# Normalised pooled values in PSUM, two value banks, and queries and keys in column halves: one change to an eight-core convolution-attention kernel

## Chip, cores and metric

The kernel runs on the 8 cores of one Trainium2 chip. Each core works on one image of four and finishes one half of its channels; the cores do not exchange data. The metric is the device time of the slowest core in microseconds, as the median of several runs. A core has TensorE (PE, matrix products), VectorE (DVE), ScalarE (ACT), GpSimd (POOL), SyncE (SP, which here issues every DMA) and 16 DMA engines. PSUM has eight banks of 128x512 float32; the kernel calls them `bank[0]` to `bank[7]`.

## What is computed

Two layers with residuals. The first normalises the image by groups, takes 3x3 average and maximum pools, projects them to queries, keys and values, and runs full attention over 4096 positions. The second normalises again, applies three depthwise convolutions of 3x3, 5x5 and 7x7, and mixes them with a learned gate. The change touches the first layer's pools and projections:

```python
x_avg = lax.reduce_window(x, 0.0, lax.add, (1, 1, 3, 3), (1, 1, 1, 1), pad) / 9.0
x_max = lax.reduce_window(x, -jnp.inf, lax.max, (1, 1, 3, 3), (1, 1, 1, 1), pad)
cat = jnp.concatenate([x_avg, x_max], axis=1)
catf = cat.reshape(b, 2 * c, n)
feat_b = jnp.einsum('oc,bcn->bon', wb, catf) + bb[None, :, None]
feat_c = jnp.einsum('oc,bcn->bon', wc, catf) + bc[None, :, None]
feat_d = jnp.einsum('oc,bcn->bon', wd, catf) + bd[None, :, None]
attn = jax.nn.softmax(jnp.einsum('bon,bom->bnm', feat_b, feat_c), axis=-1)
feat_e = jnp.einsum('bcn,bmn->bcm', feat_d, attn).reshape(b, c, h, w)
```

## The kernel before

Every engine has its own program, written out by hand in the order in which it runs, and engines wait for each other by counting semaphores. There is no scheduler.

**Pool and projection stage** (roughly 34 to 130 us). The 4096 positions are cut into `NCH` = 8 chunks of `CHUNK` = 512. For chunk q:

- POOL makes the sum pool (kind 0) in six steps (`pool_step`, steps 0 to 5, lines L354 to L369) and DVE makes the max pool (kind 1) in the same six steps. Step 0 (L354) and step 3 (L366) read two tensors from SBUF; the others of DVE read one from PSUM, since its scratch is `bank[5]`. The result goes into a slot of `ring`, which has four.
- ACT repairs the borders of the sums (`pad`, L882), then normalises: `normalise(kind, q)` (L895, two instructions) writes the float32 result back into the same slot of `ring`, in SBUF. `pool_high(kind, q)` (L904) rounds it to float16 (`cath`). DVE's `low_pool(kind, q)` (L510) subtracts that from the float32 value and so gives the float16 remainder (`catl`). "Split" means this pair of high and low parts.
- PE multiplies: `query_key_product(q)` (L1057, 12 products of 512 columns, 64 output rows) into bank 6 or 7, and `value_product(q)` (L1072, 48 products of 256 columns) into two banks, one per half h of the chunk. `valps` alternates between banks 0, 1 and banks 2, 3 until the last two chunks, so a value product has two chunks of room before it must wait for `value_low`.
- ACT and DVE split these too: `query_key_high` (L912 and L916) with `query_key_low` (L517), and `value_high(q, h)` (L922) with `value_low(q, h)` (L523).
- SP stores the parts of queries and keys into the rows of `bq` and `ck` that the scores use (L1264): six DMAs a chunk.

**Attention stage.** For block b = 0 to 127 PE makes scores (`scores(b)`, L1099) into one of the two double banks `score`, DVE takes the running maximum (`running_max(b)`, L531 to L541), ACT takes two exponentials (`exp_block(b)`, L930 and L933), POOL makes their low part (L317), SP transposes both by a DMA (L1284), and PE multiplies with the values (`values_of(b)`, L1115 to L1117). The first blocks are laced into the last two chunks of the stage before. The transposes stand on SP's queue behind all stores of queries and keys.

**Convolution stage** (from roughly 560 us): PE makes band products (L1205) whose pairs write partitions 0 to 63 and 64 to 127 of one bank.

The queue order around the change is the loop over q at the end of the DVE and ACT programs.

Of the kernel before, what the change touches and what calls it, by code (L numbers as in the profile page):

```python
# [33 lines left out]
P = 128  # L34
CT = C // P
# [47 lines left out]
def build(nc, x, wall, w7, wpw, wa1, wa2, cols, rows, consts, spread, out):  # L83
    ctx = ExitStack()
    with ctx:
# [42 lines left out]
        qk_scale = sb("qk_scale", [64, 1])  # L128
        qk_bias = sb("qk_bias", [64, 1])
# [175 lines left out]
        QK_ROWS = 16 * 6  # L305
# [65 lines left out]
        def pool(eng, op, kind, q, s_chain, s_high):  # L371
# [3 lines left out]
            if q >= RING:  # L375
                eng.wait_ge(s_high, q + 1 - RING)
# [6 lines left out]
        def valps(j, h):  # L383

            return bank[(2 * (1 - j % 2) if j < NCH - 2 else 0) + h]
# [14 lines left out]
        def _(dve):  # L400
# [42 lines left out]
            def product_scales(part):  # L443

                for i in range(part, part + 1):
# [6 lines left out]
                    q = slice(i * C8, (i + 1) * C8)  # L452
                    link(V.tensor_scalar(qk_scale[q], small[q, i:i + 1], small[q, 6 + i:7 + i],
                                         QK_TOP / (XS * WS), ALU.mult, ALU.mult))
                    link(V.tensor_scalar(qk_bias[q], col[q, BBC:BBC + 1], small[q, 6 + i:7 + i], QK_TOP,
                                         ALU.mult, ALU.mult))
# [47 lines left out]
            def low_pool(kind, q):  # L504
# [5 lines left out]
                V.tensor_tensor(catl[:, q % 2, ks, :], ring[:, kind, q % RING], cath[:, q % 2, ks, :],  # L510
# [145 lines left out]
            first = pool(dve, ALU.max, 1, 0, s_maxc, s_himax)  # L656
# [13 lines left out]
            for _ in pool(dve, ALU.max, 1, 1, s_maxc, s_himax):  # L670
                pass
            for i, _ in enumerate(pool(dve, ALU.max, 1, 2, s_maxc, s_himax)):
                if i == 0:
                    low_pool(0, 1)
                if i == 3:
                    low_pool(1, 1)

            for q in range(NCH):
                steps = pool(dve, ALU.max, 1, q + 3, s_maxc, s_himax) if q + 3 < NCH else iter(())
# [9 lines left out]
                next(steps, None)  # L689
                next(steps, None)  # L690
# [172 lines left out]
        def _(act):  # L863
# [21 lines left out]
            def normalise(kind, q):  # L885
# [508 lines left out]
```

## Time and profile before

| | |
|---|---|
| Median of 3 runs | 615.14 us (614.46 to 615.22) |
| Profiled execution, its own time | 614.91 us |
| Its span, slowest core (core 3) | 613.1 us |
| Spans of all cores | 609.4 to 613.1 us |
| PE / DVE / ACT / POOL busy over the span | 88% / 77% / 69% / 58% |
| Mean granted TensorE clock, by core | 0.964 to 0.975 |

Starts in the rows are microseconds from the start of the span. A busy share is an average over the whole kernel, so the pool and projection stage has to be read by itself. A granted clock of 1.00 means TensorE's upper level, 2.4 GHz, and 0.50 the lower, 1.2 GHz. Two instructions of one engine can overlap slightly in the trace, so the distance from start to start is what a queue pays, and that is a little under the printed duration.

### The profile page before, as it was taken

To read this page: it belongs to the slowest core of one execution; us is meant where nothing else is said; L and a number is where in the kernel's file an instruction comes from. 1 tells how busy PE (TensorE), PEld (TensorE's weight loads), DVE (VectorE), ACT (ScalarE), POOL (GpSimd) and SP (SyncE) were. 2 spreads that over 40 slices of the span, in tenths; PEclk is the share of its full clock that TensorE was granted. 3 is DMA by queue.
4 is the path that set the end of the run, shared out by engine and by line. 5 is a ranking of instruction groups with operands and counts; after the bars stand their busy time and mean duration, and the time that the engine had idled before them with its cause. 6 is when DMAs were issued, how large, how long until landed. Compare 5 with 4: busy or idle time off the path is not lost.

```text
span 613.1 us, 11445 instructions; the slowest of 8 cores (609.4 to 613.1 us)
## 1 busy us (share of the span) xinstructions
PE 537.4 (88%) x4280; PEld 413.5 (67%) x4280; DVE 472.7 (77%) x893; ACT 423.3 (69%) x546; POOL 354.0 (58%) x189
## 2 busy tenths in 40 slices
PE   1176879969999999999999999999999999954996
PEld 0144556646888778778878878878878887842554
DVE  4989999566766997897797697688678769757554
ACT  4575788767777777678678777768768877505463
POOL 2999992136766667566666666657766766500000
PEclk9998999998999999999999999999999999985899
DMA  8400000059999999999999989989999998944342
GB/s 244 160 1 10 18 22 22 25 114 138 187 168 162 159 171 183 164 172 182 165 166 184 186 157 184 198 146 172 199 167 166 185 179 160 174 63 113 98 144 84
DMA packets 291848, 85.78 MB, mean 140 GB/s; under 512 B 284624, under 2 KB 286672, under 8 KB 291792
## 3 DMA queue, kind: packets, MB, share of 16 engines
q1 hardware_dynamic: 291792, 85.04, 74.2%
q8 instruction: 34, 0.56, 0.4%
q14 instruction: 22, 0.18, 0.1%
HBM read 9.86 MB, written 5.77 MB: 25 GB/s over the span
## 4 chain that ended last, share of the span: by engine, by line
PE 58%; DVE 22%; issue 7%; ACT 5%; POOL 4%; DMA 3%; SPq 1%; DVEq 0%; POOLq 0%; ACTq 0%
PE bank L1115 15%; PE bank L1117 14%; PE bank L1116 14%; PE score L1099 7%; POOL pbuf L317 4%; DVE state L531 3%; DVE cat L510 3%; PE score L1205 2%; PE bank L1205 2%; PE bank L1057 2%; PE bank L1126 1%; DVE pbuf L818 1%; ACT padded L933 1%; DVE ring L565 1%; DVE score L354 1%
## 5 line engine op out<-in xcount | busy, mean ns | idle before, releaser
L317 POOL TENSOR_TENSOR pbuf<-padded,pbuf 128x1024 f16<-128x1024 f32 x128 | 272.4, 2129 | 164.2 <-ACT padded L933 163.5
L1115 PE MATMUL bank<-vh,cat 128*128 128x257 f16 x1024 | 282.0, 275 | 1.7 <-DVE state L557 0.6
L1117 PE MATMUL bank<-vh,cat 128*128 128x257 f16 x1024 | 279.9, 273 | 0.0
L1116 PE MATMUL bank<-vl,cat 128*128 128x256 f16 x1024 | 278.3, 272 | 0.0
L930 ACT ACTIVATE pbuf<-score,state,escale 128x1024 f16<-128x1024 f32 x128 | 154.2, 1204 | 103.0 <-DVE state L541 86.9
L531 DVE TENSOR_REDUCE state<-score 128x1 f32<-128x1024 f32 x128 | 156.2, 1221 | 70.6 <-PE score L1099 70.2
L933 ACT ACTIVATE padded<-score,state,escale 128x1024 f32<-128x1024 f32 x128 | 153.2, 1197 | 0.0
L1115 PEld LDWEIGHTS bank<-vh,cat 128*128 128x128 f16 x1024 | 99.2, 97 | 34.9 <-issue 11.4
L1116 PEld LDWEIGHTS bank<-vl,cat 128*128 128x128 f16 x1024 | 101.1, 99 | 23.1 <-issue 0.3
L1117 PEld LDWEIGHTS bank<-vh,cat 128*128 128x128 f16 x1024 | 98.7, 96 | 15.4
L1099 PE MATMUL score<-ck,bq 96*128 96x512 f16 x256 | 76.7, 381 | 6.9 <-ACT padded L933 6.9
L557 DVE SCALAR_TENSOR_TENSOR state<-state,bank 128x257 f32<-128x257 f32 x96 | 45.6, 475 | 8.0 <-PE bank L1117 7.5
L1057 PE MATMUL bank<-cat,wqk 128*64 128x512 f16 x96 | 26.4, 432 | 17.3 <-DVE cat L510 17.3
L1099 PEld LDWEIGHTS score<-ck,bq 96*128 96x128 f16 x256 | 24.5, 98 | 12.4 <-ACT padded L933 8.3
L1057 PEld LDWEIGHTS bank<-cat,wqk 128*64 128x64 f16 x96 | 11.1, 123 | 31.1 <-DVE cat L510 14.6
L534 DVE TENSOR_SCALAR state<-state,nescale 128x1 f32<-128x1 f32 x128 | 27.4, 214 | 4.5
L895 ACT ACTIVATE ring<-ring,gbias,gscale 128x512 f32<-128x512 f32 x32 | 24.2, 804 | 5.8 <-DVE ring L369 5.2
L510 DVE TENSOR_TENSOR cat<-ring,cat 128x1024 f16<-128x1024 f32 x16 | 27.6, 1752 | 0.2 <-ACT cat L904 0.2
L936 ACT ACTIVATE state<-state 128x1 f32<-128x1 f32 x96 | 27.7, 289 | 0.0
L1072 PE MATMUL bank<-wh,cat 128*128 128x256 f16 x160 | 27.3, 273 | 0.0
L565 DVE TENSOR_SCALAR ring<-state,rden 128x256 f32<-128x256 f32 x32 | 24.5, 765 | 1.1
L1205 PE MATMUL bank<-ring,pbuf 112*64 112x504 f16 (+3 forms) x168 | 21.2, 419 | 3.4 <-DVE pbuf L818 3.4
(203 smaller groups left out, 571.4 us busy)
## 6 DMA issues: line engine op xcount, KB each, us to landing
x<-x SPq DMA_DIRECT2D x8, 512.0 KB, 11.5
ring<-x1w SPq DMA_DIRECT2D x16, 224.0 KB, 3.1
cat<-pbuf SPq DMA_TRANSPOSE x128, 4.6
x1w<-x SPq DMA_DIRECT2D x8, 256.0 KB, 2.9
out<-ring SPq DMA_DIRECT2D x8, 256.0 KB, 2.1
x1w<-x SPq DMA_DIRECT2D x14, 96.0 KB, 2.9
wpws<-wpw SPq DMA_DIRECT2D x1, 768.0 KB, 10.8
pbuf<-uker SPq DMA_DIRECT2D x16, 42.9 KB
```

Source lines behind the costliest of these rows:

```text
L317: eng.tensor_tensor(pair[:, KB:2 * KB], full[:, b % FULL, :], pair[:, 0:KB], ALU.subtract).then_inc(s_done, 1)
L510: V.tensor_tensor(catl[:, q % 2, ks, :], ring[:, kind, q % RING], cath[:, q % 2, ks, :], ALU.subtract).then_inc(s_lodve, 1)
L531: V.tensor_reduce(peak[:, b:b + 1], scored(b)[:], X, ALU.max).then_inc(s_peak, 1)
L557: V.scalar_tensor_tensor(sums, sums, corr[:, b:b + 1], acc[b % 2][:, 0:C + 1], ALU.mult, ALU.add).then_inc(s_col, 1)
L930: A(split[b % SPLIT][:, 0:KB], scored(b)[:], ACT.Exp, bias=beta[:, b:b + 1], scale=escale[:])
L933: A(full[:, b % FULL, :], scored(b)[:], ACT.Exp, bias=beta[:, b:b + 1], scale=escale[:])\
L1057: ins = MM(qkps[j % 2][0:64, :], w, m, start=(i == 0), stop=(i == len(terms) - 1))
L1099: ins = MM(scored(b)[:, ts(i, CHUNK)], bq[0:96, ts(query_tile(b), P)], ck[0:96, ts(2 * kb + i, CHUNK)], start=True, stop=True)
L1115: MM(to[:, 0:C + 1], hi, vh[:, t, 0:C + 1], start=(j == 0), stop=False)
L1116: MM(to[:, 0:C], hi, vl[:, t, :], start=False, stop=False)
L1117: ins = MM(to[:, 0:C + 1], lo, vh[:, t, 0:C + 1], start=False, stop=(j == BT - 1))
L1205: ins = MM(out3[:, :, lo:hi], tmat[0:WP, u, q].rearrange("p m c -> p (m c)"), xp[0:WP, u, :, lo + d - 3:hi + d - 3], start=(i == 0), stop= ...
```

## The change

1. `normalise` writes into `score[0]` (banks 2 and 3) in place of the slot of `ring`, and `pool_high` and `low_pool` read from there. There is one such buffer for both kinds, so `normalise(kind, q)` now waits until the `low_pool` before it is done. A slot of `ring` is free as soon as it has been normalised.
2. Value products use banks 0 and 1 for all chunks, so chunk j waits for `value_low` of chunk j-1.
3. Queries and keys are made in two column halves of 256: the halves go to partitions 0 to 63 and 64 to 127 of the same 256 columns of the bank. 24 products of 256 columns replace 12 of 512; the scaling and the splits work on 128x256 in place of 64x512; SP issues 12 stores a chunk of half the size.
4. The loops of DVE and ACT over q are written in another order. Two constants of the scaling are set for both halves, which adds two chained DVE instructions to each `product_scales`.

```diff
-        qk32 = sb("qk32", [64, CHUNK])
-        qkh = sb("qkh", [64, 2, CHUNK], F16)
-        qkl = sb("qkl", [64, 2, CHUNK], F16)
+        qk32 = sb("qk32", [P, CHUNK // 2])
+        qkh = sb("qkh", [P, 2, CHUNK // 2], F16)
+        qkl = sb("qkl", [P, 2, CHUNK // 2], F16)
...
         def valps(j, h):
-            return bank[(2 * (1 - j % 2) if j < NCH - 2 else 0) + h]
+            return bank[h]
+
+        def normalised():
+            return score[0][:].rearrange("p (t n) -> p t n", t=CT)
...
-                V.tensor_tensor(catl[:, q % 2, ks, :], ring[:, kind, q % RING], cath[:, q % 2, ks, :],
+                V.tensor_tensor(catl[:, q % 2, ks, :], normalised(), cath[:, q % 2, ks, :],
                                 ALU.subtract).then_inc(s_lodve, 1)
...
+                if kind or q:
+                    act.wait_ge(s_lodve, 2 * q + kind)
                 for t in range(CT):
-                    ins = A(slot[:, t, :], slot[:, t, :], ACT.Identity,
+                    ins = A(normalised()[:, t, :], slot[:, t, :], ACT.Identity,
...
-                    ins = MM(qkps[j % 2][0:64, :], w, m, start=(i == 0), stop=(i == len(terms) - 1))
+                    for half in range(2):
+                        tokens = ts(half, CHUNK // 2)
+                        ins = MM(qkps[j % 2][ts(half, 64), 0:CHUNK // 2], w, m[:, tokens],
+                                 start=(i == 0), stop=(i == len(terms) - 1))
...
-                    if j >= 2:
-                        pe.wait_ge(s_vlo, 2 * (j - (2 if j < NCH - 2 else 1)) + h + 1)
+                    if j:
+                        pe.wait_ge(s_vlo, 2 * (j - 1) + h + 1)
...
-                        sp.dma_start(dst[ts(i, C8), ts(j, CHUNK)], part[ts(half, C8), j % 2, :])\
-                            .then_inc(s_qk[j % 2], 16)
+                        for u in range(2):
+                            sp.dma_start(dst[ts(i, C8), ts(2 * j + u, CHUNK // 2)], part[ts(2 * u + half, C8), j % 2, :])\
+                                .then_inc(s_qk[j % 2], 16)
```

The loops in which the order changes, DVE first and ACT after it:

```diff
             for q in range(NCH):
                 if q:
                     value_low(q - 1, 1)
-                next(steps, None)
                 if 1 < q + 1 < NCH:
                     low_pool(0, q + 1)
-                    low_pool(1, q + 1)
                 next(steps, None)
                 if q < NCH - 1:
                     query_key_low(q)
                 next(steps, None)
+                if q + 1 < NCH:
+                    low_pool(1, q + 1)
                 next(steps, None)
...
             for q in range(NCH):
+                if q:
+                    value_high(q - 1, 1)
+                if q == NCH - 1:
+                    exp_block(1)
+                if 1 < q + 1 < NCH:
+                    pool_high(0, q + 1)
                 if q < NCH - 1:
                     query_key_high(q)
-                if q == 0:
-                    normalise(1, 1)
-                    pool_high(1, 1)
-                ahead = q + 2 < NCH
-                if ahead:
-                    normalise(0, q + 2)
+                if q + 1 < NCH:
+                    normalise(1, q + 1)
+                    pool_high(1, q + 1)
                 if q == NCH - 2:
                     exp_block(0)
                 value_high(q, 0)
...
-                if ahead:
-                    normalise(1, q + 2)
-                if ahead:
-                    pool_high(0, q + 2)
-                    pool_high(1, q + 2)
-                value_high(q, 1)
+                if q + 2 < NCH:
+                    normalise(0, q + 2)
```

DVE's queue for one chunk before, from step 0 of the max pool to the end of the round (L510 is `low_pool`, L517 `query_key_low`, L523 `value_low`, the others are pool steps):

```order
80 L354 TENSOR_TENSOR score<-x 128x512
81 L510 TENSOR_TENSOR cat<-ring,cat 128x1024 x2
82 L358 TENSOR_TENSOR padded<-score,x 128x8x64
83 L517 TENSOR_TENSOR qkl<-qk,qkh 64x512
84 L363 TENSOR_TENSOR padded<-score,x 128x8x64
85 L366 TENSOR_TENSOR score<-padded 128x512
86 L368 TENSOR_TENSOR ring<-score,padded 128x512
87 L523 SCALAR_TENSOR_TENSOR vl<-bank,vh 128x512
88 L369 TENSOR_TENSOR ring<-score,padded 128x512
89 L523 SCALAR_TENSOR_TENSOR vl<-bank,vh 128x512
```

And DVE's queue for one chunk with the change (L515 is `low_pool`, L522 `query_key_low`, L528 `value_low`):

```order
84 L515 TENSOR_TENSOR cat<-score,cat 128x1024
85 L354 TENSOR_TENSOR score<-x 128x512
86 L522 TENSOR_TENSOR qkl<-qk,qkh 128x256
87 L358 TENSOR_TENSOR padded<-score,x 128x8x64
88 L515 TENSOR_TENSOR cat<-score,cat 128x1024
89 L363 TENSOR_TENSOR padded<-score,x 128x8x64
90 L366 TENSOR_TENSOR score<-padded 128x512
91 L528 SCALAR_TENSOR_TENSOR vl<-bank,vh 128x512
92 L368 TENSOR_TENSOR ring<-score,padded 128x512
93 L369 TENSOR_TENSOR ring<-score,padded 128x512
94 L528 SCALAR_TENSOR_TENSOR vl<-bank,vh 128x512
```

The two remainders, which stood side by side, are parted by two pool steps and the remainder of the queries and keys, and each reads PSUM (`score`).

ACT's queue for one chunk before (L912 and L916 are `query_key_high`, L882 `pad`, L895 `normalise`, L922 `value_high`, L904 `pool_high`):

```order
44 L912 ACTIVATE qk<-bank,qk_bias,qk_scale 64x512
45 L916 ACTIVATE qkh<-qk 64x512
46 L882 ACTIVATE ring<-ring,miss 128x8x2 x2
47 L895 ACTIVATE ring<-ring,gbias,gscale 128x512 x2
48 L922 ACTIVATE vh<-score 128x2x256
49 L895 ACTIVATE ring<-ring,gbias,gscale 128x512 x2
50 L904 ACTIVATE cat<-ring 128x1024 x2
51 L922 ACTIVATE vh<-score 128x2x256
```

And with the change (L917 and L921 are `query_key_high`, L885 `pad`, L900 `normalise`, L927 `value_high`, L909 `pool_high`):

```order
44 L927 ACTIVATE vh<-bank 128x2x256
45 L909 ACTIVATE cat<-score 128x1024
46 L917 ACTIVATE qk<-bank,qk_bias,qk_scale 128x256
47 L921 ACTIVATE qkh<-qk 128x256
48 L900 ACTIVATE score<-ring,gbias,gscale 128x512 x2
49 L909 ACTIVATE cat<-score 128x1024
50 L927 ACTIVATE vh<-bank 128x2x256
51 L885 ACTIVATE ring<-ring,miss 128x8x2 x2
52 L900 ACTIVATE score<-ring,gbias,gscale 128x512 x2
```

Before, both pools of chunk q+2 were normalised and rounded within round q. Now the sums of chunk q+2 are normalised at the end of round q, and the maxima of chunk q+1 are normalised only in round q, between the two remainders of DVE.

## Rows read from the trace of the kernel before

**Rows 1.** Busy time by stretch: engines, then granted clock, DMA share, GB/s.
```profile
58.30:71.90 13.60, 10.79 (x61) 6.64 (x61) 13.33 (x15) 11.62 (x17) 13.05 (x9) 0.80 0.05 14
71.90:82.60 10.70, 8.11 (x60) 5.85 (x60) 10.63 (x12) 7.73 (x12) 10.31 (x7) 1.00 0.08 21
100.90:109.00 8.10, 8.09 (x61) 5.88 (x62) 8.03 (x13) 7.29 (x15) 0.00 (x0) 1.00 0.09 24
...
150.00:200.00 50.00, 49.90 (x422) 40.78 (x420) 35.65 (x68) 39.16 (x47) 34.59 (x17) 1.00 0.94 172
```

**Rows 2.** Timeline of PE: start, duration, operation, idle before it and its releaser.
```profile
58.31 5.33 PE L1057 MATMUL bank<-cat,wqk 128*64 128x512 f16 x12 [5.12 <-DVE cat L510]
71.89 2.78 PE L1057 MATMUL bank<-cat,wqk 128*64 128x512 f16 x12 [2.79 <-DVE cat L510]
100.91 2.78 PE L1057 MATMUL bank<-cat,wqk 128*64 128x512 f16 x12 [0.45 <-DVE cat L510]
...
115.29 2.78 PE L1057 MATMUL bank<-cat,wqk 128*64 128x512 f16 x12 [0.39 <-DVE cat L510]
```

**Rows 3.** Timeline of DVE in the pool stage: the instructions that lengthen, and when.
```profile
54.48 1.58 DVE L366 TENSOR_TENSOR score<-padded 128x512 f32<-128x512 f32 x1
59.72 1.36 DVE L354 TENSOR_TENSOR score<-x 128x512 f32<-128x512 f32 x1
75.91 0.68 DVE L523 SCALAR_TENSOR_TENSOR vl<-bank,vh 128x512 f16<-128x512 f32 x1
...
77.70 0.69 DVE L354 TENSOR_TENSOR score<-x 128x512 f32<-128x512 f32 x1
78.30 4.28 DVE L510 TENSOR_TENSOR cat<-ring,cat 128x1024 f16<-128x1024 f32 x2
83.10 1.18 DVE L517 TENSOR_TENSOR qkl<-qk,qkh 64x512 f16<-64x512 f32 x1
84.92 1.08 DVE L366 TENSOR_TENSOR score<-padded 128x512 f32<-128x512 f32 x1
98.51 2.35 DVE L510 TENSOR_TENSOR cat<-ring,cat 128x1024 f16<-128x1024 f32 x2
101.38 0.68 DVE L517 TENSOR_TENSOR qkl<-qk,qkh 64x512 f16<-64x512 f32 x1
```

**Rows 4.** Timeline of POOL: its last pool step before the attention.
```profile
94.99 1.64 POOL L369 TENSOR_TENSOR ring<-pairs_col,padded 128x512 f32<-128x512 f32 x1
```

**Rows 5.** Timeline of ACT in one chunk.
```profile
95.16 0.77 ACT L912 ACTIVATE qk<-bank,qk_bias,qk_scale 64x512 f32<-64x512 f32 x1 [1.88 <-PE bank L1057]
95.97 0.63 ACT L916 ACTIVATE qkh<-qk 64x512 f16<-64x512 f32 x1
...
98.95 1.51 ACT L895 ACTIVATE ring<-ring,gbias,gscale 128x512 f32<-128x512 f32 x2
100.50 2.00 ACT L904 ACTIVATE cat<-ring 128x1024 f16<-128x1024 f32 x2
```

**Rows 6.** Timeline of PE in the convolution: products in column halves.
```profile
590.22 9.11 PE L1205 MATMUL bank<-ring,pbuf 112*64 112x512 f16 x84 [1.33 <-DVE pbuf L818]
```

**Rows 7.** Timeline of SP's queue at the end of the stage.
```profile
121.37 1.13 SPq L1264 DMA_DIRECT2D ck<-qkh x2
...
124.40 0.58 SPq L1264 DMA_DIRECT2D bq<-qkl x1
125.09 26.48 SPq L1284 DMA_TRANSPOSE cat<-pbuf x7
```

**Rows 8.** The page's DMA issues: the transposes, median us from issue to landing.
```profile
cat<-pbuf SPq DMA_TRANSPOSE x128, 4.6
```

**Rows 9.** Timeline of PE where the attention starts.
```profile
129.77 0.60 PE L1099 MATMUL score<-ck,bq 96*128 96x512 f16 x2 [2.25 <-ACT padded L933]
136.55 1.03 PE L1099 MATMUL score<-ck,bq 96*128 96x512 f16 x2 [3.52 <-ACT padded L933]
...
147.25 0.61 PE L1099 MATMUL score<-ck,bq 96*128 96x512 f16 x2 [1.14 <-ACT padded L933]
```

More of the change, by code:

```diff
@@ L304, in build @@
         hops = {}
-        QK_ROWS = 16 * 6
+        QK_ROWS = 16 * 12
         def wait_low(eng, b):
@@ L451, in product_scales @@
                     link(V.reciprocal(small[:, 6 + i:7 + i], small[:, 4 + i:5 + i]))
[L452 to L456, printed above, removed]
+                    for half in range(2):
+                        q = slice(64 * half + i * C8, 64 * half + (i + 1) * C8)
+                        link(V.tensor_scalar(qk_scale[q], small[q, i:i + 1], small[q, 6 + i:7 + i],
+                                             QK_TOP / (XS * WS), ALU.mult, ALU.mult))
+                        link(V.tensor_scalar(qk_bias[q], col[q, BBC:BBC + 1], small[q, 6 + i:7 + i], QK_TOP,
+                                             ALU.mult, ALU.mult))
                 if not part:
@@ L655, in _ @@
             weight_scales()
-            first = pool(dve, ALU.max, 1, 0, s_maxc, s_himax)
+            first = pool(dve, ALU.max, 1, 0, s_maxc, s_nmax)
             for c in range(NCH):
@@ L669, in _ @@
             low_pool(1, 0)
-            for _ in pool(dve, ALU.max, 1, 1, s_maxc, s_himax):
+            for _ in pool(dve, ALU.max, 1, 1, s_maxc, s_nmax):
                 pass
-            for i, _ in enumerate(pool(dve, ALU.max, 1, 2, s_maxc, s_himax)):
+            for i, _ in enumerate(pool(dve, ALU.max, 1, 2, s_maxc, s_nmax)):
                 if i == 0:
                     low_pool(0, 1)
-                if i == 3:
-                    low_pool(1, 1)
             for q in range(NCH):
-                steps = pool(dve, ALU.max, 1, q + 3, s_maxc, s_himax) if q + 3 < NCH else iter(())
+                steps = pool(dve, ALU.max, 1, q + 3, s_maxc, s_nmax) if q + 3 < NCH else iter(())
                 if q:
                     value_low(q - 1, 1)
-                next(steps, None)
                 if 1 < q + 1 < NCH:
                     low_pool(0, q + 1)
-                    low_pool(1, q + 1)
                 next(steps, None)
@@ L911, in query_key_high @@
                     act.wait_ge(s_qkl, j)
-                A(qk32[:], qkps[j % 2][0:64, :], ACT.Identity, bias=qk_bias[:], scale=qk_scale[:]).then_inc(s_qk32, 1)
+                A(qk32[:], qkps[j % 2][:, 0:CHUNK // 2], ACT.Identity, bias=qk_bias[:], scale=qk_scale[:]).then_inc(s_qk32, 1)
                 act.wait_ge(s_qk32, j + 1)
@@ L982, in _ @@
                     query_key_high(NCH - 1)
[L983 to L992 removed]
+                if q + 2 < NCH:
+                    normalise(0, q + 2)
+            exp_block(2)
+            value_high(NCH - 1, 1)
             for b in range(EARLY, BLOCKS):
@@ L1056, in query_key_product @@
                 for i, (w, m) in enumerate(terms):
-                    ins = MM(qkps[j % 2][0:64, :], w, m, start=(i == 0), stop=(i == len(terms) - 1))
+                    for half in range(2):
+                        tokens = ts(half, CHUNK // 2)
+                        ins = MM(qkps[j % 2][ts(half, 64), 0:CHUNK // 2], w, m[:, tokens],
+                                 start=(i == 0), stop=(i == len(terms) - 1))
                 ins.then_inc(s_qkps, 1)
@@ L1233, in _ @@
             for q in range(NCH):
-                if q >= RING:
-                    pool_.wait_ge(s_lodve, lows_by(q - RING))
-                for i, _ in enumerate(pool(pool_, ALU.add, 0, q, s_sumc, s_hisum)):
+                for i, _ in enumerate(pool(pool_, ALU.add, 0, q, s_sumc, s_nsum)):
                     if (q, i) == (0, 3):
```

18 lines of the change are left out of this document (7 added, 11 removed).

## The prediction, made before the changed kernel ran

> **What bounds the kernel now.** I read the busy times by stretch first, because shares of the whole span mix three stages. In the attention stage PE is busy 49.9 of 50 us [rows 1]; nothing in the change alters its instructions there, so whatever the pool and projection stage gains or loses moves the rest of the kernel as a block, if the start of the attention moves with it. Next I read PE's timeline for the starts of the query and key products, my milestones. I call the one of chunk q QK(q): QK(1) at 58.31, QK(2) at 71.89, QK(5) at 100.91, QK(7) at 115.29 [rows 2]. From QK(2) to QK(3) pass 10.7 us in which DVE is busy 10.63 and PE 8.11, and PE idles before each QK for `low_pool`, line L510 of DVE [rows 1, 2]. So DVE bounds the stage until about QK(5), and PE (8.09 of 8.1) from there on [rows 1].
>
> Then DVE's timeline shows why it is slow. Two L510 take 4.28 us at 78.3 but 2.35 us at 98.5; L517 takes 1.18 at 83.1 and 0.68 at 101.4 [rows 3]. POOL's last pool step ends at 96.6 [rows 4]. Instructions with one operand in PSUM, as L523 at 75.91, take 0.68 beside POOL too [rows 3]. So the instructions of DVE with two SBUF operands stretch while POOL pools: L510, L517, and pool steps 0 and 3 (L354, L366).
>
> **Normalised values in PSUM.** L510 now has one PSUM operand. I price it like the undisturbed pair, 2.35/2, about 1.17 us, in place of up to 2.14. L517 has 256 elements a partition in place of 512; the step from 512 to 1024 costs 0.49 (0.68 to 1.17), so 256 fewer take 0.68 to about 0.43; it still has two SBUF operands, so I take 0.65 while POOL runs. Steps 0 and 3 stay exposed: 0.69 to 1.36, and 1.08 to 1.58 [rows 3]; I take 0.95 and 1.0, near the lower ends, since POOL no longer competes with L510 and its own instructions are shorter. ACT's `normalise` has no row with this destination; 1.51 for the pair is one bound, and 1.26, twice the 0.63 of L916 without a per-channel scale, the other [rows 5]. I take 1.47, since it is the same instruction but for the target. `pool_high` from PSUM: 1.0, half of the L904 pair [rows 5].
>
> On ScalarE the Trainium skill, page "ScalarE: Activation LUTs", section on what happens to an element ("ScE→PSUM is faster than ScE→SBUF"), speaks for the lower end; by it the two chains below would each be about 0.2 us shorter a chunk.
>
> **The new round.** The single buffer makes ACT and DVE take turns, so I walk one round from the start of `low_pool(0)`. DVE: `low_pool(0)` 1.15, step 0 0.95, L517 0.65, step 1 0.6 would reach `low_pool(1)` after 3.35. But that needs `normalise(1)` 1.47 and `pool_high(1)` 1.0 after `low_pool(0)`, with 0.2 for three handovers: 3.85. So 0.5 of stall. Behind ACT's new wait stand `pool_high`, `value_high` and at one remove PE's next value product, which has 2 us of slack in a round. From there `low_pool(1)` 1.15, step 2 0.7, step 3 1.0, value remainder 0.6, step 4 0.7, step 5 0.6, value remainder 0.6: 5.35 in all. The round is 9.2 us; I use 9.15. ACT's other work (sums of chunk q+2, two value parts, queries and keys at 0.56 + 0.42 in place of 0.77 + 0.63 [rows 5]) needs about 7.5 and fits. PE needs 5.3 for values and about 2 for QK and fits, so two value banks instead of four cost nothing here: `value_low` of a half is done while PE still works on the other half and on QK, 2.6 us and more. Without that cover it would cost its 0.6 and `value_high`'s 0.6 a half. If every exposed DVE step pays its longest row, the round is 10.0 with no stall; if none does, the stall grows and it is 8.8.
>
> **Column halves.** Nearest row: the convolution's 84 products of about 498 columns in halves take 9.11 us, 0.107 each after the pipeline's end [rows 6], half of 498 columns at 2.4 GHz. So halves run in pairs and 24 products of 256 columns could take 12 x 0.107 + 0.15, 1.45 us. The other bound is that no two products with a weight load start closer than 0.107 anywhere I looked, giving 24 x 0.107 + 0.15, 2.7, as now. I take 2.0.
>
> The Trainium skill, page "TensorE: Matmul & The Clock Gate", part 3 on packing small matmuls, states that a weight load overlaps a running product only where the row group differs; the two column halves share theirs, and by that rule the halves would save little and QK stay at its upper bound. The convolution's 0.107 in halves, with one row group for both, speaks against it.
>
> It matters little: in the rounds ACT reaches `query_key_high` about 1 us after QK is done, so QK is on the path at QK(7) alone, at most 1.3 us.
>
> **Sum, on the profiled execution** (span 613.1, its time 614.91, that is 0.2 under the median of 615.14).
>
> 1. Up to QK(1). The extra scaling constants add 0.5 on the chain before the first `normalise` and 0.5 more behind it; L510 saves about 0.7, 0.7 and 1.1 at its first three uses. But `low_pool(1, 1)` now stands after steps 4 and 5 of chunk 2 and steps 0 and 1 of chunk 3, with L517: 0.7 + 0.8 + 1.1 + 0.6 + 0.65, 3.9 us of work moved ahead of it. I walk it to 58.8, 0.5 later than now; DVE is further on by that work.
> 2. QK(1) to QK(5): now 42.6 [rows 2]. New: a first round of 9.5, as TensorE starts at half clock (granted 0.80 in that stretch [rows 1]), and three of 9.15: 36.95. Gain 5.65, QK(5) at 95.75.
> 3. QK(5) to QK(7): now 14.4 [rows 2], PE-bound. New, the turn-taking bounds. To QK(6): steps 2 to 5 and a value remainder 3.3, value remainder 0.6, `low_pool(0)` 1.2, `normalise` 1.47, `pool_high` 1.0, `low_pool(1)` 1.2, handovers 0.3: 9.1. To QK(7): `normalise(0, 7)` 1.47, value part 0.5, `pool_high` 1.0, queries and keys 1.0 beside `low_pool(0)` 1.2, `normalise` 1.47, `pool_high` 1.0, `low_pool(1)` 1.2, handovers and waits 0.8: 8.6. Loss 3.3, QK(7) at 113.45, a gain of 1.85. So more than half of the gain is given back, and PE stands for 3.5 us ahead of QK(7).
> 4. QK(7) to steady attention. Now scores of block 8 start at 147.25, and PE is full from there [rows 9]. After a gap of 2.79 PE came back at the upper clock level, 2.4 GHz; after one of 3.52 at 136.55 at the lower, 1.2 GHz, where one pair of scores takes 1.03 in place of 0.60 [rows 2, 9]. So I expect the lower level at QK(7) too: QK(7) 2.8, scores(1) 0.85, the second half of the values of chunk 6 3.6, then scores(2) and chunk 7 at full clock: 126.4, 0.5 ahead of now. SP's queue: six issues at 0.606 each ((124.40 - 121.37)/5 [rows 7]) become twelve. The first can go at 119.0 (ACT: first exponentials until 117.4, a value part 0.5, queries and keys 1.0), so the first transpose goes at 126.3 and not 125.09 [rows 7], and with 4.6 to land [rows 8] the first value block starts at 130.9, 0.7 later than now. Scores(3) waits for the last stores, at 127.6 and 0.7 later than now. Both are hidden, as scores(5) waits for ACT's exponential of block 3; this hangs on `value_high(7, 1)` behind `exp_block(2)` as now, and comes at 136.0 by my walk, 0.55 earlier. Its gap on PE is then 133.5 to 136.0, 2.5 us and no longer 3.52. With 2.5 I expect the upper clock to hold: block 1's values take 2.6 in place of 5.1, and the loop of scores, maximum and exponential of blocks 5 to 8 walks to 143.8 for scores(8), against 147.25.
>
> Net: 3.4 earlier. I round the gain down to 3.0, since step 4 gives it back where a gap is a few tenths longer. Forecast 615.1 - 3.0 = **612.1 us**.
>
> **Rivals.**
>
> - *Given back wholly.* The gap ahead of scores(5) stays near 3.5 us and TensorE starts at the lower level as now. Then only the 0.55 stays, with the error of steps 1 to 3 around it: 613.9 to 615.5, about 614.6. For it: the gaps of 5.12 and of 3.52 both end in slow products [rows 2, 9]. Against: the first value block starts 0.7 later, so its gap shrinks even if nothing else moves.
> - *Slower: POOL still stretches DVE.* Steps 0 and 3 and L517 pay their longest rows in each round (1.36, 1.58, 1.0). The round is 10.0, QK(7) comes at 113.45 + 4 x 0.85 = 116.85, 1.55 later than now, and the end with it: 616.7. It decides from a round of 9.7 on, where QK(7) is level with 115.29. For it: POOL, too, waits less and so fills more of the time. Against: step 0 at 77.70 took 0.69 beside POOL [rows 3].
> - *More than forecast.* The round is 8.8, QK(7) is not at half clock, and QK takes 1.45: 1.4 + 1.0 more, about 609.5. For it: ACT's new destination has no row and could be cheaper.
> - *The change does not do what it says.* L510 with a PSUM operand and a float16 SBUF operand still stretches beside POOL: 2 us more a round, the time of the slower rival or worse. Against: L523 has the same pair of operands and stays at 0.68.
>
> **How the numbers follow.** Forecast case (610.8 to 613.5) 0.45; given back 0.23; slower, both rivals together, 0.16; more than forecast 0.16. A difference of 0.2%, 1.2 us, is about what a measurement can tell from no change, so the borders are 613.9 and 616.3. Faster 0.61, same 0.23, slower 0.16. The range from 608.5 to 616.3 leaves out the ends of the last two cases.
>
> **What would show it.** L510 at 1.2 us each from 45 us on and no longer 2.1; rounds of about 9.2 from QK(1) to QK(5) and about 9 after; QK near 2 us; a PE idle of 3 to 4 us ahead of QK(7), with half clock after it; the first transpose about 1 us later; scores(5) after a gap of under 3 us. The forecast is wrong if the rounds after QK(5) fall to PE's 7.5, as then ACT's chain is shorter than I price it, or if the rounds before it stay above 9.7.

## Result: 0.4% slower, and the profile after

The changed kernel takes 617.4 us (616.35 to 618.16) against 615.1 for the kernel before: a ratio of 1.0037, with a 95% interval of 1.0024 to 1.005. Forecast was 612.1. Runs 5 to 8 below, and the kernel before beside them, ran at a lowered clock (about 630 us), so they count by their ratios alone; every ratio compares runs in the same state.

The pool and projection stage went nearly as forecast. PE's timeline (start, duration, operation, idle before it and its releaser) has the query and key products that answer to [rows 2]:

```profile
59.08 2.77 PE L1061 MATMUL bank<-cat,wqk 128*64 128x256 f16 x24 [6.75 <-DVE cat L515]
68.01 1.50 PE L1061 MATMUL bank<-cat,wqk 128*64 128x256 f16 x24 [0.65 <-DVE cat L515]
...
96.76 1.50 PE L1061 MATMUL bank<-cat,wqk 128*64 128x256 f16 x24 [1.59 <-DVE cat L515]
105.76 1.50 PE L1061 MATMUL bank<-cat,wqk 128*64 128x256 f16 x24 [1.59 <-DVE cat L515]
...
114.39 2.77 PE L1061 MATMUL bank<-cat,wqk 128*64 128x256 f16 x24 [3.96 <-DVE cat L515]
```

This is core 2, the slowest. QK(7) starts at a median of 113.5 over the cores (114.9 before), so the stage gains 1.4 us. DVE's timeline, for [rows 3], shows `low_pool` (L515) no longer stretched, and the two instructions with two SBUF operands (L522, L366) stretched more than I allowed in the rounds in which POOL still pools:

```profile
64.57 1.49 DVE L522 TENSOR_TENSOR qkl<-qk,qkh 128x256 f16<-128x256 f32 x1
65.98 0.68 DVE L358 TENSOR_TENSOR padded<-score,x 128x512 f32<-128x512 f32 x1
66.73 1.23 DVE L515 TENSOR_TENSOR cat<-score,cat 128x1024 f16<-128x1024 f32 x1
67.87 0.68 DVE L363 TENSOR_TENSOR padded<-score,x 128x512 f32<-128x512 f32 x1
68.59 1.71 DVE L366 TENSOR_TENSOR score<-padded 128x512 f32<-128x512 f32 x1
```

POOL and ACT, for [rows 4, 5]: POOL's last pool step ends at 87.0, no longer 96.6, and `normalise` into PSUM takes 1.48 for the pair.

```profile
85.67 1.36 POOL L369 TENSOR_TENSOR ring<-pairs_col,padded 128x512 f32<-128x512 f32 x1
87.88 1.48 ACT L900 ACTIVATE score<-ring,gbias,gscale 128x512 f32<-128x512 f32 x2 [0.45 <-DVE cat L515]
```

SP's queue at the end of the stage, for [rows 7], then PE where the attention starts, for [rows 9]:

```profile
119.46 2.41 SPq L1268 DMA_DIRECT2D ck<-qkh  x4
...
126.48 1.23 SPq L1268 DMA_DIRECT2D bq<-qkl  x2
127.82 7.14 SPq L1288 DMA_TRANSPOSE cat<-pbuf  x3
```

```profile
129.05 0.59 PE L1104 MATMUL score<-ck,bq 96*128 96x512 f16 x2 [1.56 <-DMA bq<-qkl]
...
132.49 0.39 PE L1120 MATMUL bank<-vh,cat 128*128 128x257 f16 x1 [1.73 <-DMA cat<-pbuf]
...
137.44 0.60 PE L1104 MATMUL score<-ck,bq 96*128 96x512 f16 x2
```

The first value block now waits for a DMA on every core, and scores(3) on six of eight. The twelve stores take 8.36 us of SP's queue (119.46 to 127.82), 0.70 each. The value block starts at the lower clock level (0.39 to 0.42 for one product, 0.27 at the upper; granted clock 0.52 from 132.5 to 137.4), lasts until 137.4, and scores(5) stands behind it in PE's queue. To follow the rest I use DVE's running maximum of a block, which every core's trace has 128 times. Medians over the cores, in us (the last column: from the last maximum to the last reciprocal of the attention, the minimum and maximum of the cores):

| kernel | QK(7) | first transpose | maximum 8 | maximum 127 | end of attention |
|---|---|---|---|---|---|
| before | 114.9 | 124.7 | 146.1 | 524.9 | 17.0 to 17.1 |
| changed | 113.5 | 126.9 | 146.2 | 525.0 | 18.4 to 20.0 |

So the 1.4 us gained at QK(7) are gone at block 8. From there to block 127 both kernels run alike. The loss is in the last 20 us of the attention, some 400 us behind the loops that changed. Timelines of DVE, POOL and PE there in the changed kernel (core 2) and two windows of the same core (PE, PEld, DVE, ACT, POOL busy, granted clock, DMA share, GB/s):

```profile
524.90 0.61 DVE L652 TENSOR_TENSOR ring<-w7s,cut 128x294 f32<-128x294 f32 x1
...
528.05 1.16 DVE L655 TENSOR_TENSOR mk_first<-mk_first,l 128x6 f32<-128x6 f32 x1
529.25 2.83 DVE L579 TENSOR_SCALAR x<-x,res 128x512 f32<-128x512 f32 x2
532.00 1.09 DVE L562 SCALAR_TENSOR_TENSOR state<-state,bank 128x257 f32<-128x257 f32 x2
...
527.06 2.13 POOL L317 TENSOR_TENSOR pbuf<-padded,pbuf 128x1024 f16<-128x1024 f32 x1 [1.88 <-ACT padded L938]
529.67 2.12 POOL L317 TENSOR_TENSOR pbuf<-padded,pbuf 128x1024 f16<-128x1024 f32 x1 [0.48 <-ACT padded L938]
...
532.62 0.27 PE L1120 MATMUL bank<-vh,cat 128*128 128x257 f16 x1 [2.02 <-DVE state L562]
...
532.00:534.00 2.00, 1.38 (x10) 1.09 (x11) 1.47 (x5) 0.00 (x0) 0.00 (x0) 0.80 1.06 214
534.00:536.00 2.00, 2.00 (x11) 1.42 (x10) 0.00 (x0) 0.00 (x0) 0.00 (x0) 0.50 1.04 209
```

And the same place in the kernel before (core 3), where `residual_part` is L574 and `collect` L553 and L557:

```profile
525.92 0.43 DVE L553 COPY state<-bank 128x257 f32<-128x257 f32 x1 [0.22 <-issue]
526.26 0.46 DVE L647 TENSOR_TENSOR ring<-w7s,cut 128x294 f32<-128x294 f32 x1
...
529.27 1.00 DVE L650 TENSOR_TENSOR mk_first<-mk_first,l 128x6 f32<-128x6 f32 x1
530.30 1.00 DVE L574 TENSOR_SCALAR x<-x,res 128x512 f32<-128x512 f32 x2
531.22 0.47 DVE L557 SCALAR_TENSOR_TENSOR state<-state,bank 128x257 f32<-128x257 f32 x1
...
528.12 2.13 POOL L317 TENSOR_TENSOR pbuf<-padded,pbuf 128x1024 f16<-128x1024 f32 x1 [1.87 <-ACT padded L933]
530.89 2.40 POOL L317 TENSOR_TENSOR pbuf<-padded,pbuf 128x1024 f16<-128x1024 f32 x1 [0.64 <-ACT padded L933]
```

`residual_part(7)` is two scalings of the image in SBUF. In the changed kernel POOL's last low part (L317) starts 0.42 us after the pair's first instruction and holds the second: 2.83 us in place of 1.00, on every core. `collect` stands behind it, and PE waits 2.02 us for `collect`. Before, POOL started 0.59 after the pair and was itself the one that took longer, 2.40 in place of 2.12. On five of eight cores the clock then falls to the lower level (0.80 and 0.50 in the windows), which makes 20.0 of 18.4.

The Trainium skill, page "Perfetto Trace Analysis", section "Optimizing Scalar/DVE Operations", states that GpSimd and VectorE share an SBUF read port, and that an operation of VectorE that uses both of its ports holds it alone. The traces agree in so far as the two engines do hold each other here, POOL by 0.28 us (2.40 against 2.12) and DVE by 1.83 (2.83 against 1.00), and the one that starts second is held; which ports an instruction uses they do not show.

What shifted the two by 0.17 us is in the same rows. Ahead of the copy L553 the kernel before has 0.22 us in which DVE waits for nothing that the profile shows. The changed kernel has no such gap there, so its maximum 127, ACT's exponential and POOL's low part come earlier: counted from the start of maximum 126, POOL starts after 6.75 us in place of 6.91. The pair does not come earlier (6.32 in both): DVE's instructions beside POOL take up what was gained, L652 with 0.61 for the 0.46 of L647, and L655 with 1.16 for the 1.00 of L650. These last two end, within 0.02 us, with POOL's low part before (529.19 on core 2 of the changed kernel, 530.25 on core 3 of the one before).

DVE's timeline shows such gaps in both kernels, on every core at the same instruction. In the kernel before they stand ahead of its instructions 230, 498 and 764, counted from 0 over all that the trace has of DVE (183.8, 353.7 and 525.9 us of core 3). In the changed kernel they stand ahead of 499 and 677, and no later one shows; core 2:

```profile
349.89 0.48 DVE L562 SCALAR_TENSOR_TENSOR state<-state,bank 128x257 f32<-128x257 f32 x1 [0.25 <-issue]
...
467.11 0.48 DVE L562 SCALAR_TENSOR_TENSOR state<-state,bank 128x257 f32<-128x257 f32 x1 [0.27 <-issue]
```

The column halves add four small instructions to DVE's program, 897 in place of 893.

### The profile page after: what moved, and what is told of

It is laid out like the page before. It is cut to its first block, busy times and chain, and to the rows that moved or that the text cites. A ratio compares the mean times of both kernels' runs of the same rounds, so it can differ in the third digit from the quotient of the medians.

```text
span 615.3 us, 11704 instructions; the slowest of 8 cores (611.2 to 615.3 us)
## 1 busy us (share of the span) xinstructions
PE 532.3 (87%) x4376; PEld 416.7 (68%) x4376; DVE 468.8 (76%) x897; ACT 419.4 (68%) x546; POOL 343.9 (56%) x189
## 4 chain that ended last, share of the span: by engine, by line
PE 62%; DVE 24%; ACT 6%; issue 4%; DMA 3%; SPq 1%; DVEq 0%; POOL 0%; ACTq 0%
PE bank L1120 16%; PE bank L1122 16%; PE bank L1121 16%; PE score L1104 8%; DVE state L536 4%; DVE cat L515 3%; PE bank L1210 2%; ACT score L900 2%; PE score L1210 2%; PE bank L1131 1%; ACT cat L909 1%; DVE ring L570 1%; DVE score L366 1%; DVE state L562 1%; DVE pbuf L821 1%
## 5 line engine op out<-in xcount | busy, mean ns | idle before, releaser
L317 POOL TENSOR_TENSOR pbuf<-padded,pbuf 128x1024 f16<-128x1024 f32 x128 | 272.4, 2128 | 172.4 <-ACT padded L938 172.4
L1077 PE MATMUL bank<-wh,cat 128*128 128x256 f16 x256 | 46.2, 283 | 3.7 <-DVE vl L528 3.7
L900 ACT ACTIVATE score<-ring,gbias,gscale 128x512 f32<-128x512 f32 x32 | 23.7, 773 | 20.1 <-DVE cat L515 19.9
L1077 PE MATMUL bank<-wl,cat 128*128 128x256 f16 x128 | 36.2, 283 | 0.0
L1061 PE MATMUL bank<-cat,wqk 128*64 128x256 f16 x192 | 15.8, 329 | 20.8 <-DVE cat L515 20.8
L1077 PEld LDWEIGHTS bank<-wh,cat 128*128 128x128 f16 x256 | 26.1, 102 | 9.8 <-DVE vl L528 4.8
L1061 PEld LDWEIGHTS bank<-cat,wqk 128*64 128x64 f16 x192 | 12.4, 133 | 24.4 <-DVE cat L515 19.7
```

The lines of the kernel that those rows point to most:

```text
L317: eng.tensor_tensor(pair[:, KB:2 * KB], full[:, b % FULL, :], pair[:, 0:KB], ALU.subtract).then_inc(s_done, 1)
L900: ins = A(normalised()[:, t, :], slot[:, t, :], ACT.Identity, bias=gbias[:, kind, t:t + 1], scale=gscale[:, t:t + 1])
L1077: ins = MM(out_ap, s, m, start=(i == 0), stop=(i == len(terms) - 1))
```

## Experiments

**T1:** the loss is the held pair. **T2:** it is the twelve stores and the late first transpose. **T3:** the rounds after QK(5). **T4,** put up after run 4: the number of DVE's instructions moves the gap and with it the pair, so four instructions more are enough. The end of the attention, the last column of the table above, is "the end" below.

**1 and 2. The pair moved away,** in the changed kernel and in the one before:

```diff
-                dve.wait_ge(s_xk, CT * (g + 1))
+                dve.wait_ge(s_xk, CT * (g + 1 if g < NCH - 2 else NCH))
...
-                if g == NCH - 2:
-                    yield from missed_first()
-                    yield from residual_part(NCH - 1)
+                if g == NCH - 3:
+                    yield from residual_part(NCH - 1)
+                if g == NCH - 2:
+                    yield from missed_first()
```

> The changed kernel, with one step of DVE moved: residual_part(7), the last two scalings of the image, is issued two blocks groups earlier (behind the work of chunk 5 in the attention, near block 111) and no longer at block 127. Nothing else differs. T1 (the loss sits at the end of the attention, where this pair takes 2.83 us beside POOL in place of 1.00 and PE stands 2.0 us and then often falls to half clock): from the last scores to the last value product 17.3 to 17.5 us on all cores, as in the kernel before, and not 18.4 to 20.2; the time falls by 1.5 to 3 us, to 614.4 to 616.0. T2 (the loss sits at the start of the attention, by the doubled stores and the first transpose) and T3 (it sits in the rounds after QK(5)): no change in the time beyond 0.5 us, 617 to 618.

> The kernel before with the same move of residual_part(7). T1: the pair was not held there (1.00 us for both, last scores to last value product 17.2 to 17.4), so the time stays within 0.3 us of 615.1. If the move gives 1 us or more here too, the pair is a cost of both kernels and does not explain the difference between them.

Measured: 1.0008 (0.999 to 1.0026) for the changed kernel, 0.9999 (0.9984 to 1.0014) for the one before. T1 holds in size: by the middle values 0.3 points of the changed kernel's 0.37 go with the move (the two intervals overlap a little), and the kernel before gains nothing. The expectation of the end was too tight: 16.2 to 19.8 us. Where it stays long, PE now waits for the last transposes (core 3 of run 1, PE's timeline):

```profile
539.55 0.28 PE L1121 MATMUL bank<-vh,cat 128*128 128x257 f16 x1 [1.97 <-DMA cat<-pbuf]
```

**3. The changed kernel without the column halves** (12 products of 512 columns, six stores, four scaling instructions):

```diff
-                    for half in range(2):
-                        tokens = ts(half, CHUNK // 2)
-                        ins = MM(qkps[j % 2][ts(half, 64), 0:CHUNK // 2], w, m[:, tokens],
-                                 start=(i == 0), stop=(i == len(terms) - 1))
+                    ins = MM(qkps[j % 2][0:64, :], w, m, start=(i == 0), stop=(i == len(terms) - 1))
```

> The changed kernel without the column halves: query_key_product is 12 products of 512 columns on 64 partitions again, with six stores a chunk; normalised values in PSUM, the order and the two value banks stay. T2 (the twelve stores make the first transpose late): the first transpose goes at 124 to 125 us in place of 126.2 to 127.8, the first value block at 129.5 or so; if the start of the attention is what keeps the gain from showing, scores(8) comes 1 to 2 us earlier and the time falls by as much, to about 615.5 to 616.5. T1: the tail (last scores to last value product) stays at 18.4 to 20.2 if it does not depend on when the attention starts; the time is within 1 us of 617.4. T3 (order after QK(5)): QK(7) still at 113 to 115, rounds of 9 us; ACT needs 0.4 us more a chunk for queries and keys and L522 0.3 to 0.5 more, so rounds grow by up to 0.5.

Measured: 1.0001 (0.999 to 1.0013). The pair takes 1.00 and the end 17.0 to 17.4, about as before. So PSUM, order and banks alone cost nothing that the interval can tell, and gain nothing either: maximum 8 comes at 146.6, although QK(7) starts at 113.5 and the first transpose goes at 123.2, 1.5 earlier than before. So the gain of the stage is lost at the start of the attention without late stores too, and T2 cannot be all that takes it. PE's timeline of core 2 shows where the gain of QK(7) went:

```profile
114.31 4.25 PE L1058 MATMUL bank<-cat,wqk 128*64 128x512 f16 x12 [2.69 <-DVE cat L514]
...
136.90 1.04 PE L1100 MATMUL score<-ck,bq 96*128 96x512 f16 x2 [3.52 <-ACT padded L937]
```

After a wait of 2.69 us most of the product is at 1.2 GHz (granted clock 0.66 from 114.0 to 118.5) and it takes 4.1 to 4.5 us over the cores, in place of the 2.78 of [rows 2]. Scores(5) then comes behind the same 3.52 us, and at the same lower level, as in [rows 9].

**4. The kernel before with the column halves alone:** the lines of that diff the other way round, with the twelve stores and the eight scaling instructions.

> The kernel before with the column halves alone: 24 products of 256 columns in pairs, queries and keys on 128 partitions and 256 columns, twelve stores a chunk. QK takes 1.5 us in place of 2.78. T2: the first transpose goes about 2 us later than the 124.0 to 125.1 of before, scores(8) later by 0 to 2 us, the time 615.1 to 617. Rival (halves are harmless, the pool stage gains by shorter QK, L517 and ACT parts): QK(7) 1 to 2 us earlier, time 613.5 to 615.1.

Measured: 1.0032 (1.0019 to 1.0046). The halves alone bring the loss. QK(7) starts 2.7 us earlier, at 112.2, and takes 1.50. But the first transpose goes at 127.1 and maximum 8 comes at 146.3, no earlier than before; the pair takes 2.83 and the end 18.4 to 20.0. Run 3 has the rounds of T3 without a loss, and run 4 the loss without them, so nothing is left for T3. Both T1 and T2 were still in the halves, which run 5 takes apart:

**5 and 9. The kernel before, with its four scaling instructions issued twice:**

```diff
                     q = slice(i * C8, (i + 1) * C8)
-                    link(V.tensor_scalar(qk_scale[q], small[q, i:i + 1], small[q, 6 + i:7 + i],
-                                         QK_TOP / (XS * WS), ALU.mult, ALU.mult))
-                    link(V.tensor_scalar(qk_bias[q], col[q, BBC:BBC + 1], small[q, 6 + i:7 + i], QK_TOP,
-                                         ALU.mult, ALU.mult))
+                    for _ in range(2):
+                        link(V.tensor_scalar(qk_scale[q], small[q, i:i + 1], small[q, 6 + i:7 + i],
+                                             QK_TOP / (XS * WS), ALU.mult, ALU.mult))
+                        link(V.tensor_scalar(qk_bias[q], col[q, BBC:BBC + 1], small[q, 6 + i:7 + i], QK_TOP,
+                                             ALU.mult, ALU.mult))
```

> The kernel before, whole columns and six stores, with the four small scaling instructions of DVE (qk_scale and qk_bias) issued twice: eight where there were four, as many as with the column halves, and nothing else; what they compute is the same. T4 (the number of DVE's instructions shifts a hiccup of 0.22 us in DVE's queue, which in the kernel before falls at the copy of collect near 523.8 us and keeps POOL's last low part 0.17 us back; without it POOL's L317 starts between the two instructions of residual_part(7) and holds the second): the pair takes 2.83 us in place of 1.00, the distance from the last maximum's scores to the last value product is 18.7 to 20.4 in place of 17.5, the time 616.3 to 618, ratio about 1.003, although neither products nor stores changed. T2 (the loss comes from the twelve stores and the late first transpose): 615.1, ratio within 0.001 of 1, pair at 1.00 us.

> The kernel before with the four scaling instructions of DVE issued twice, once more, since in the first such run every core had a low clock and only its trace could be compared. T4: residual_part(7) takes 2.83 us on every core as it did there, and the ratio to the kernel before is 1.002 to 1.005, the same as for the changed kernel and for the column halves alone. If the ratio is within 0.001 of 1 although the pair is held, the held pair is not what costs the time.

Measured: 1.0023 (1.0004 to 1.0042) and 1.0021 (1.0002 to 1.0041). All sixteen cores of the two traces have the pair at 2.82 to 2.85 us. DVE, POOL and PE in run 9 (core 2):

```profile
465.81 0.48 DVE L558 SCALAR_TENSOR_TENSOR state<-state,bank 128x257 f32<-128x257 f32 x1 [0.26 <-issue]
...
526.74 1.16 DVE L651 TENSOR_TENSOR mk_first<-mk_first,l 128x6 f32<-128x6 f32 x1
527.93 2.83 DVE L575 TENSOR_SCALAR x<-x,res 128x512 f32<-128x512 f32 x2
...
528.35 2.12 POOL L317 TENSOR_TENSOR pbuf<-padded,pbuf 128x1024 f16<-128x1024 f32 x1 [0.48 <-ACT padded L934]
...
531.30 0.27 PE L1116 MATMUL bank<-vh,cat 128*128 128x257 f16 x1 [2.01 <-DVE state L558]
```

These are the changed kernel's rows, 0.42 between the pair and POOL included, while its products and stores are those of before (QK(7) at 114.9, first transpose at 124.8 on core 2). Four tiny instructions in the first 41 us hold an engine at 528 us. This is the cause of more than half of the loss by the middle values (0.21 of 0.37 points), and T2 cannot give it. The intervals are too wide to say whether the halves cost something beside it. The gaps bear T4 out: runs 4, 5 and 9 have 897 instructions and the gaps of the changed kernel (499 and 677), run 3 has 893 and those of the kernel before (230, 498 and 764), on every core. What makes the gaps was not tried.

**6 and 10. The keys of chunk 7 first.** From the version of run 1; the queries of chunk 7 are not needed before block 16:

```diff
+            last_rows(((s_qkh, 1, ck, 0, qkh), (s_qkh, 1, ck, 1, qkh), (s_qkl, 1, ck, 2, qkl)), s_qk[1])
...
                 sp.dma_start_transpose(turned_of(b), split[b % SPLIT]).then_inc(s_pt[b % TURNED], 16)
+                if b == 0:
+                    last_rows(((s_qkh, 0, bq, 0, qkh), (s_qkh, 0, bq, 2, qkh), (s_qkl, 0, bq, 1, qkl)), s_lastq)
```

> The changed kernel with residual_part(7) moved ahead (as in the first run) and with SP's queue in another order at its end: of chunk 7 the six stores of the keys first, then the first transpose, then the six of the queries, which no score needs before block 16. Theory: the first transpose goes at 122.5 to 124 us in place of 126.2 to 127.8, the first value block starts at about 128.5 in place of 131.5, and the scores of block 5 no longer wait for it; then ACT's chain of exponentials is what is last, and scores(3) comes 2 us earlier with the keys, so DVE's maximum of block 8 comes at 143.5 to 145.5 in place of 145.2 to 147.1, and the time is about 613.5 to 614.5, 0.2% below the kernel before. Rival (the start is bound by half clock and by ACT, not by stores): maximum 8 stays at 145.2 to 147, time 615 to 616.

> The changed kernel, residual_part(7) moved ahead and the keys of chunk 7 stored ahead of the first transpose, once more at an ordinary clock. On the undisturbed cores of the run before, the first transpose went at 123.2 and DVE's maximum of block 8 came at 144.4 to 146.5. Theory (with the stores out of the way the start is bound by TensorE at 1.2 GHz at QK(7) and by ACT): 0 to 1 us below the run with the moved pair alone, 614 to 615.5. Rival (the stores were what bound the start): 613 to 613.8.

Measured: 1.0004 (0.9972 to 1.0036), then 0.9996 (0.9975 to 1.0017). The first transpose goes at 123.2, 3.6 us earlier than in run 1, and maximum 8 stays at 144.3 to 147.4. Scores(5) is then bound by ACT's exponential, as in the kernel before (run 10, core 2):

```profile
135.27 1.04 PE L1108 MATMUL score<-ck,bq 96*128 96x512 f16 x2 [3.52 <-ACT padded L940]
```

So the stores were one bound of two that lie close together, and taking one away brings 0.1 points, less than the intervals can tell.

**7 and 11. The same, and PE kept busy** ahead of QK(7):

```diff
                     if j == NCH - 2 and i == 11:
+                        pe.wait_ge(s_qk32, NCH - 2)
+                        for _ in range(14):
+                            MM(bank[7], identh[:], wh[:, 0:2, :].rearrange("p k n -> p (k n)"), start=True, stop=True)
                         query_key_product(NCH - 1)
```

> The same as the last, and with 14 products of 512 columns without use, written to bank 7, ahead of the query and key product of chunk 7, where TensorE stands for 3 to 3.6 us. Theory: TensorE is at 2.4 GHz there, that product takes 1.5 us in place of 2.77 and the second half of chunk 6's values 2.6 in place of up to 5, so the scores of block 1 come about 1.5 us earlier and what follows by 1 to 2; 612.5 to 614. Rival (nothing behind the product is bound by it, or the throttle takes the cycles back elsewhere): no change against the last run.

> The same with the 14 products without use ahead of the query and key product of chunk 7. Theory: the maximum of block 8 at 143.5 to 145 and the time 612.5 to 614, ratio 0.996 to 0.998. Rival (the cycles come back as dips elsewhere): no change against the run with the keys first.

Measured: 0.9959 (0.9935 to 0.9982) and 0.9962 (0.995 to 0.9975), the second with 612.3 us. This version beats both kernels. PE and SP of its slowest core, core 7:

```profile
110.74 3.18 PE L1169 MATMUL bank<-wh,identh 128*128 128x512 f16 x14
114.87 1.50 PE L1063 MATMUL bank<-cat,wqk 128*64 128x256 f16 x24 [0.95 <-DVE cat L516]
116.30 0.60 PE L1108 MATMUL score<-ck,bq 96*128 96x512 f16 x2
...
122.36 1.19 SPq L1282 DMA_DIRECT2D ck<-qkl  x2
123.67 2.16 SPq L1303 DMA_TRANSPOSE cat<-pbuf  x1
...
539.80 0.28 PE L1124 MATMUL bank<-vh,cat 128*128 128x257 f16 x1 [1.32 <-DMA cat<-pbuf]
```

QK(7) takes 1.50 and not 2.77, scores(1) 0.60 and not 1.03. The wait of PE shrinks to 0.95, and all of it stays at 2.4 GHz (granted clock 1.00 from 105 to 125). The median of maximum 127 is 523.9, 1.3 us below run 10, and the ratio 0.34 points lower. But the two are not one chain. On every core of run 11 PE waits 1.2 to 1.3 us for one of the last transposes (the last row), so its end takes 17.6 to 17.7, against 16.2 on six cores of run 10 and 18.6 on the other two; by the medians the attention ends at 541.5 in both. On the core where it ends last it is 543.2 against 544.2, and the convolution takes 68.0 us against 68.9. That the products bring the time down is shown; which way all of it reaches the end is not.

**8 and 12. Without the column halves:** run 3 with the lines of runs 7 and 11, and run 11 with those of run 3.

> The changed kernel without the column halves (as the third run), with the same 14 products without use ahead of the query and key product of chunk 7. There that product took 4.5 us at 1.2 GHz in place of 2.78, and the 1.3 us by which it started earlier than in the kernel before were gone at its end. Theory (that is where the gain of the other two parts went): the product takes 2.8 us, the maximum of block 8 comes 1 to 2 us earlier than the 145.4 to 148.3 there, time 613.5 to 614.5. Rival: the gain is lost again further on, at ACT's exponentials or by a gap at half clock ahead of scores(5): 615.0 to 615.6.

> The changed kernel without the column halves, with residual_part(7) moved ahead, the keys of chunk 7 stored first (three stores, then the first transpose, then the three of the queries) and the 14 products without use. Against the last run this leaves out the column halves alone: the query and key product takes 2.8 us and not 1.5, the chunk has six stores and not twelve. Theory (the halves bring a shorter product and ACT part ahead of scores(1), the stores no longer matter): 0.5 to 1.5 us slower than the last run, 613.5 to 615. Rival (the halves bring nothing at all): the same time within 0.5 us.

Measured: run 8 1.0014 (0.9994 to 1.0033), so the 1 to 2 us expected of it did not show. On cores 2 and 3, whose mean granted clock was 0.97, the product does take 2.78, and maximum 8 comes at 143.1 and 146.3. Run 12 gives 0.9983 (0.9962 to 1.0005). By the middle values the halves are worth 0.2 points (1.3 us) against run 11 once their two side effects are gone; the intervals overlap, so it is likely, not shown.

## Why the prediction was wrong

The changed kernel came 5.3 us later than forecast. By the medians block 8 came 0.1 later, where the sum had it 3.4 earlier (3.0 after rounding): step 4, which was to add 1.6 to the gain, took 1.5 from it, and step 2 missed 0.7. The rest, 1.4 to 3.0 by core, came behind block 127, where the first step counts nothing.

- **What bounds the kernel.** The step that put the time outside the range is the first: "whatever the pool and projection stage gains or loses moves the rest of the kernel as a block". From block 8 to block 127 it does (378.8 us from maximum to maximum in both, by the medians). Behind that, 1.4 to 3.0 us came at a place that I had not looked at, because its instructions were the same. Runs 1, 5 and 9 put it there.
- **Step 1.** QK(1) at 57.7 to 59.2, 0.3 later than before by the medians, forecast 0.5 later (58.8). The scaling constants were priced at their 0.5 us and at nothing else; what they did to the order of DVE and POOL at 529 us had no term.
- **Step 2.** Forecast 36.95 from QK(1) to QK(5), measured 37.7 (8.9, 9.9, 9.9, 8.9). Mis-sized: L522 at 0.65, measured 1.27 to 1.53 beside POOL, and the max pool's step 3 at 1.0, measured 1.65 to 1.71 in the two middle rounds (0.70 in the others). The stall of 0.5 was 0 to 0.2 in the first three rounds, since a slower DVE gives ACT its time, and 1.19 in the fourth, where POOL is done and L522 takes 0.42. L515 (1.17) measured 1.22, `normalise` (1.47) 1.48, `pool_high` (1.0) 1.02. The two middle rounds are nearly those of the slower rival (10.0); they stop where POOL does, at 87.0 in place of 96.6, an end that I had not moved. The Trainium skill, page "ScalarE: Activation LUTs", section "Step-by-step: what each stage is for", states that "ScE→PSUM is faster than ScE→SBUF"; here the pair took 1.48 into PSUM against the 1.51 of [rows 5].
- **Step 3.** From QK(5) to QK(7) 17.6, forecast 17.7; PE idle 3.96, forecast 3.5, and 1.2 GHz after it. Right. That QK(7) starts at a median of 113.5, where 113.45 was forecast, is luck: the forecast was made on the slowest core, where QK(7) stood at 115.29, and its gain of 1.85 was 1.4 by the medians and 0.9 from slowest core to slowest core.
- **Column halves.** I took 2.0 between 1.45 and 2.7. The product takes 1.50. The rule of the Trainium skill, page "TensorE: Matmul & The Clock Gate", part 3, that a weight load overlaps a product only where the row group (the strips of input rows of the array) differs, would have left it near 2.7, since both halves use all 128 rows; the measurement decides against it for these products.
- **Step 4.** Forecast was the first transpose at 126.3, a value block at 2.4 GHz from 130.9, scores(5) at 136.0. Measured: 127.8 (median 126.9), 132.5 at 1.2 GHz, 137.4. The step that failed is "With 2.5 I expect the upper clock to hold", and with it the term of 3.4 us. PE rested in three pieces there (1.56, 0.41 and 1.73 us, with little between), and I had counted only the one ahead of scores(5). The length of one gap was too little to go by: run 3 came to the lower level after 2.69 us, and [rows 2] kept the upper after 2.79. The stores were mis-sized too, at 0.61 each, where twelve took 0.70 each. At block 8 the time is that of the rival "given back wholly", 146.2 against 146.1, by another way: not a gap of 3.5 us ahead of scores(5), but the value block ahead of it at half clock.
- **The rivals.** The slower rival (616.7) came true by its number and not by its mechanism: POOL did stretch L522 or step 3 in three of the four rounds, and QK(7) still came earlier; what cost the time was POOL holding DVE once, at 529 us.

The stage's gain of 1.4 us, less all of it at the start of the attention, plus the 1.4 to 3.0 of the held pair, gives 1.4 to 3.0 by core; the slowest core took 2.3 us more.

## What to carry to other kernels

When a change leaves a later stage's instructions alone, still look there for pairs of engines that compete for the same memory with a margin of some tenths of a microsecond: a few instructions more, far ahead, can turn who comes first. Test such a suspicion by adding the same number of instructions without use to the kernel before. And ahead of a gap that ends at the lower clock level, count all the waits near it, or fill them: here 3.2 us of products without use brought the middle value from 614.3 to 612.3 us.

## What the runs showed of the hardware that was not expected

- DVE has gaps of 0.22 to 0.27 us in which it waits for nothing visible. They stand at the same instruction on all cores: 268 and 266 of its instructions apart in the kernel before, 178 in the changed one. Four instructions added near the start moved them (runs 4, 5 and 9), and with the pair issued earlier, in run 2, the last gap lay one instruction of the program earlier.
- Two scalings of 128x512 float32 in SBUF take 1.00 us, or 2.83 when POOL's 2.12 us operation starts 0.42 after the first and not 0.59.
- 24 products of 256 columns in two column halves, each with all 128 rows, take 1.50 us, against 2.78 for 12 of 512 columns, both at 2.4 GHz.
- A subtraction of 128x256 with both float32 and float16 operands in SBUF takes 0.42 us alone and 1.27 to 1.53 beside POOL, longer than one of 128x1024 with an operand in PSUM (1.22).
